# Attention on one core: three buffers for the q and k parts, splits in even blocks, the sync engine's program written out, one small sum by tensor_reduce

## The edit

The parts get a third buffer, and pair n uses buffer n modulo 3; the load of its parts waits for the transposed scores of pair n-3. The splits of pair n and its low parts are made in the even block 2(n-2), its parts are loaded at the head of the odd block 2(n-2)+1. The sync engine's loop is written out, with constant addresses. The two halves of the softmax sums are joined by a tensor_reduce over a rearranged view, where a tensor_tensor added them. The semaphores' starting values, which shifted some counts, go. The rest of the diff renames arguments to fit.

```diff
@@ -660,10 +660,10 @@
...
-        BLOCKS = TURNS * NB
+        BLOCKS, PAIRS = TURNS * NB, TURNS * NB // 2
...
-        kq = [m.sb(f"kq{p}", [QK_ROWS, 2, 4, S], F16) for p in range(2)]
+        kq = [m.sb(f"kq{p}", [QK_ROWS, 2, 4, S], F16) for p in range(3)]
...
@@ -683,7 +683,7 @@
...
-        s_in, s_qk, s_v = m.sem("qk_in"), m.sems("qk_parts_in", 2), m.sems("v_in", 2)
+        s_in, s_qk, s_v = m.sem("qk_in"), m.sems("qk_parts_in", 3), m.sems("v_in", 2)
...
@@ -727,20 +727,26 @@
...
-            def load_raw(n, b, g):
-                wait_apart(sync, s_split, n * 4 + 4)
+            def load_raw(n):
+                b, g = n // G, n % G
+                if n > 0:
+                    wait_apart(sync, s_split, n * 4)
                 for o, src in enumerate((kT_s, qT_s)):
-                    sync.dma_start(raw[:, o:o + 1, :], src[bass.ds(b * P, P), bass.ds(g, 1), :]).then_inc(s_in, 16)
-
-            def load_parts(n, par):
-                wait_apart(sync, s_lo, n * 2 + 4)
+                    sync.dma_start(raw[:, o:o + 1, :], src[b * P:(b + 1) * P, g:g + 1, :]).then_inc(s_in, 16)
+
+            def load_parts(n):
+                par = n % 3
+                wait_apart(sync, s_lo, n * 2 + 2)
+                if n >= 3:
+                    wait_apart(sync, s_st, (n - 2) * 32)
...
+            def load_v(n):
+                b, g = n // G, n % G
+                sync.dma_start(v[n % 2][:, :, :], v_s[b * P:(b + 1) * P, :, g * P:(g + 1) * P]).then_inc(s_v[n % 2], 16)
...
@@ -765,93 +771,77 @@
...
-            def turn(i, first, last):
-                nxt, after = (i + 1) % TURNS, (i + 2) % TURNS
-                for t in range(NB):
-                    blk = i * NB + t
-                    if t == 2 and not last:
-                        wait_apart(sync, s_st, i * (16 * NB) + 32)
-                        load_parts(i * 2 + 2, 0)
-                        load_raw(i * 2 + 3, nxt // 2, (nxt % 2) * 2 + 1)
-                        wait_apart(sync, s_pv, blk * 4 + 2)
-                        load_v(0, nxt // 2, (nxt % 2) * 2)
-                    spread_sums(blk)
-                    if t == 1 and not first:
-                        store_oT(i - 1, 1, blk + 2)
-                    if t == 3:
-                        store_oT(i, 0, blk + 2)
-                    if last and t < NB - 1:
-                        load_max_rows(blk + 1, by_dve[place[blk, "maxima"]], (t + 1) % NB // 2, (t + 1) % 2)
-                    if not last:
-                        load_max_rows(blk + 1, i * (NB * 33) + by_dve[place[t, "maxima"]], (t + 1) % NB // 2, (t + 1) % 2)
-                    store_recips(blk)
...
-                if not last:
-                    wait_apart(sync, s_st, i * (16 * NB) + 16 * NB)
-                    load_parts(i * 2 + 3, 1)
-                    load_raw(i * 2 + 4, after // 2, (after % 2) * 2)
-                    wait_apart(sync, s_pv, i * (4 * NB) + 4 * NB + 2)
-                    load_v(1, nxt // 2, (nxt % 2) * 2 + 1)
-
-            turn(0, True, False)
-            with sync.Fori(1, TURNS - 1) as i:
-                turn(i, False, False)
-            turn(TURNS - 1, False, True)
...
+            for blk in range(BLOCKS):
+                n = blk // 2
+                if blk % 2 == 1 and n + 2 < PAIRS:
+                    load_parts(n + 2)
+                if blk % 2 == 1 and n + 3 < PAIRS:
+                    load_raw(n + 3)
+                spread_sums(blk)
+                if blk % 2 == 0 and 0 < n and n + 1 < PAIRS:
+                    wait_apart(sync, s_pv, blk * 4 + 2)
+                    load_v(n + 1)
+                if blk % 2 == 1 and n > 0:
+                    store_oT(n - 1, blk + 2)
+                if blk + 1 < BLOCKS:
+                    load_max_rows(blk + 1, place[blk, "maxima"])
+                store_recips(blk)
+                load_recips(blk)
+                store_first_sums(blk)
...
@@ -863,22 +853,20 @@
...
-                            if t % 2 == 1 and i + 1 < TURNS and (p, j) in ((2, 0), (3, 2)):
-                                low_part(i * 2 + (2 + t // 2), 0 if p == 2 else 1)
+            for blk in range(BLOCKS):
+                for p in range(4):
+                    for j in (0, 2):
+                        if j == 0 and p % 2 == 0 and blk + p > 0:
+                            pool.wait_ge(s_sum, blk * 2 + p // 2)
+                        pool.wait_ge(s_exp, blk * 16 + (p * 4 + j + 4))
+                        pool.tensor_tensor(pair_sum[:, p, j:j + 2, :], probT[:, p % 2, j:j + 2, 0, :], probT[:, p % 2, j:j + 2, 1, :],
+                                           ALU.add).then_inc(s_pre, 2)
+                        if blk % 2 == 0 and blk // 2 + 2 < PAIRS and (p, j) in ((2, 0), (3, 2)):
+                            low_part(blk // 2 + 2, 0 if p == 2 else 1)
...
@@ -926,7 +914,7 @@
...
-                dve.tensor_tensor(all_sums[:, :], some_sums[:, 0, :], some_sums[:, 1, :], ALU.add).then_inc(s_added, 1)
+                dve.tensor_reduce(all_sums[:, :], some_sums.rearrange("p o c -> p c o"), axis=AX.X, op=ALU.add).then_inc(s_added, 1)
...
@@ -980,36 +965,34 @@
...
-                            if t % 2 == 1 and j == 1 and i + 1 < TURNS:
-                                n, q = i * 2 + (2 + t // 2), t // 2
-                                if p == 0:
-                                    act.wait_ge(s_in, n * 32 + 32)
-                                    act.wait_ge(s_lo, n * 2 + 2)
-                                    act.wait_ge(s_qk[1 - q], (i + 1 + q) * (12 * 16))
-                                    act.sem_inc(s_mark, 1)
-                                split(n, p // 2, p % 2)
+                        n = blk // 2 + 2
+                        if blk % 2 == 0 and j == 1 and n < PAIRS:
+                            if p == 0:
+                                act.wait_ge(s_in, n * 32 + 32)
+                                act.wait_ge(s_lo, n * 2)
+                                act.wait_ge(s_qk[(n - 1) % 3], ((n - 1) // 3 + 1) * (12 * 16))
+                                act.sem_inc(s_mark, 1)
+                            split(n, p // 2, p % 2)
...
@@ -1027,11 +1010,11 @@
...
-            def make_scores(u, t, j, n):
-
-                par, qt, half = t // 2 % 2, n // 2, n % 2
+            def make_scores(u, blk, j, n):
+
+                par, qt, half = blk // 2 % 3, n // 2, n % 2
...
@@ -1082,40 +1065,37 @@
...
-                        needed = blk + 1 + p // 2 < BLOCKS
-                        if needed and p == 2 and t == 0:
-                            pe.wait_ge(s_qk[1], i * (12 * 16) + 12 * 16)
-                        if needed and p == 2 and t == 2:
-                            pe.wait_ge(s_qk[0], i * (12 * 16) + 24 * 16)
+                    ahead, n = blk + 1 + p // 2, blk // 2 + 1
+                    needed = ahead < BLOCKS
+                    if needed and p == 2 and blk % 2 == 0:
+                        pe.wait_ge(s_qk[n % 3], (n // 3 + 1) * (12 * 16))
...
```

More of the change, by code:

```diff
@@ L740, in load_parts @@
                                        hi_lo[j * HD:(j + 1) * HD, k_part:q_part + 1:q_part - k_part, :]).then_inc(s_qk[par], 16)
-            def load_v(par, b, g):
-                sync.dma_start(v[par][:, :, :], v_s[bass.ds(b * P, P), :, bass.ds(g * P, P)]).then_inc(s_v[par], 16)
+            def load_v(n):
+                b, g = n // G, n % G
+                sync.dma_start(v[n % 2][:, :, :], v_s[b * P:(b + 1) * P, :, g * P:(g + 1) * P]).then_inc(s_v[n % 2], 16)
             def spread_sums(blk):
@@ L766, in load_recips, with load_max_rows @@
                 sync.dma_start(recip[:, :], recip_s.unsqueeze(1).broadcast_to([4, HD, CH])).then_inc(s_rb, 16)
-            def load_max_rows(batch, done, par, half):
-                wait_apart(sync, s_red, done)
+            def load_max_rows(blk, u):
+                wait_apart(sync, s_red, by_dve[u])
                 sync.dma_start(rows_s.rearrange("r (a c) -> a r c", c=P), max_rows[:, :, :]).then_inc(s_md, 16)
-                wait_apart(sync, s_md, batch * 16 + 16)
-                sync.dma_start(kq[par][QK:QK + 2, 1, :, half * CH:(half + 1) * CH], rows_s.rearrange("r (j c) -> r j c", c=CH)).then_inc(s_mr, 16)
@@ L775, in store_oT @@
-            def store_oT(i, par, done):
-                wait_apart(sync, s_out, done)
[L777 to L787, removed]
@@ L788, in _, with store_oT @@
-            load_raw(2, 0, 2)
-            load_max_rows(0, 33, 0, 0)
+                wait_apart(sync, s_md, blk * 16 + 16)
+                sync.dma_start(kq[blk // 2 % 3][QK:QK + 2, 1, :, blk % 2 * CH:(blk % 2 + 1) * CH],
+                               rows_s.rearrange("r (j c) -> r j c", c=CH)).then_inc(s_mr, 16)
+            def store_oT(n, done):
+                b, g = n // G, n % G
+                wait_apart(sync, s_out, done)
+                sync.dma_start(oT_s[b * P:(b + 1) * P, g:g + 1, :], oT[:, n % 2:n % 2 + 1, :]).then_inc(s_o[n % 2], 16)
@@ L790, in _ @@
+            for n in range(2):
+                load_raw(n)
```

(147 more changed lines are left out.)

## The computation

```python
def _L0_xattn_ref(q, k, v, Wq, bq, Wk, bk, Wv, bv, Wo, bo, use_causal_mask):
    ...
    qh = _split_heads(q @ Wq + bq, B)
    kh = _split_heads(k @ Wk + bk, B)
    vh = _split_heads(v @ Wv + bv, B)
    logits = jnp.einsum('bhqd,bhkd->bhqk', qh, kh) / jnp.sqrt(jnp.asarray(PROJ_DIM, jnp.float32))
    if use_causal_mask:
        tril = jnp.tril(jnp.ones((S, S), dtype=logits.dtype))
        logits = logits + jnp.log(tril * 1e-09 + 1e-09)
    attn = jax.nn.softmax(logits, axis=-1)
    out = jnp.einsum('bhqk,bhkd->bhqd', attn, vh)
    ...
```

## Baseline

| | before |
|---|---|
| time, median of 3 | 3634.07 us |
| the profiled execution's own time | 3636.28 us |
| its span | 3634.5 us |
| granted TensorE clock, mean | 0.975 |
| PE busy | 3416.4 us (94%) |
| DVE busy | 2542.5 us (70%) |
| ACT busy | 2150.0 us (59%) |
| POOL busy | 1657.3 us (46%) |
| DMA queue q1 | 205340 packets, 442.82 MB, 37.0% of 16 engines |

### Its profile

One profiled execution on the slowest core, in us unless ns is written; L12 is line 12 of the kernel. 1 busy time (PEld: TensorE's weight loads), 2 busy tenths in 40 slices (PEclk: granted clock), 3 DMA queues, 4 the chain that ended last, 5 costly groups with the idle time before them and its releaser, 6 DMA issues. The chain is left out here.

```text
span 3634.5 us, 55525 instructions
## 1 busy us (share of the span) xinstructions
PE 3416.4 (94%) x19242; PEld 1385.1 (38%) x19242; DVE 2542.5 (70%) x4050; ACT 2150.0 (59%) x2525; POOL 1657.3 (46%) x810
## 2 busy tenths in 40 slices
PE   6999996999999999999999999978869999899999
PEld 3444442333333333333333333324434444344444
DVE  7777774777777777777777777736854444477775
ACT  3444442676776776666767667655645555466664
POOL 0000001687877878778778788766641111100000
PEclk9999997999999999999999999998989999999999
DMA  5445444123323223232232332317864445566653
GB/s 195 162 167 179 162 154 126 52 61 87 81 69 89 68 78 92 59 88 78 73 87 66 81 92 61 87 33 279 302 219 185 185 185 200 205 257 236 244 212 115
DMA packets 218568, 495.42 MB, mean 136 GB/s; under 512 B 46320, under 2 KB 80240, under 8 KB 191608
## 3 DMA queue, kind: packets, MB, share of 16 engines
q1 hardware_dynamic: 205340, 442.82, 37.0%
q10 hardware_dynamic: 13056, 50.33, 3.4%
HBM read 256.08 MB, written 186.67 MB: 122 GB/s over the span
## 5 line engine op out<-in xcount | busy, mean ns | idle before, releaser
L908 DVE TENSOR_REDUCE p_half_max<-p_scores 128x1 f32<-128x512 f32 x2048 | 1283.3, 683 | 390.3 <-PE p_scores L1034 375.3
L874 POOL TENSOR_TENSOR p_pair_sum<-p_probT 128x1024 f32<-128x1024 f32 x512 | 1206.1, 2361 | 400.9 <-ACT p_probT L1000 400.9
L1000 ACT ACTIVATE p_probT<-p_scoresT 128x1024 f32<-128x1024 f32 x1024 | 1011.5, 1022 | 376.9 <-PE p_scoresT L1053 242.8
L1034 PE MATMUL p_scores<-p_kq 96*128 96x512 f16 x2048 | 705.8, 388 | 62.2 <-DMA p_kq<-p_hi_lo 54.2
L1053 PE MATMUL p_scoresT<-p_kq 106*128 106x512 f16 x2048 | 644.2, 381 | 5.5 <-ACT p_probT L1000 5.3
L1062 PE MATMUL p_acc<-p_probT,p_v 128*32 128x512 f32 x4112 | 507.7, 600 | 0.0
L1034 PEld LDWEIGHTS p_scores<-p_kq 96*128 96x128 f16 x2048 | 191.0, 97 | 643.6 <-DVE p_half_max L908 357.6
L1473 PE MATMUL p_acc<-p_hi,all_win 128*128 128x512 f16 x1024 | 389.7, 381 | 12.2 <-POOL p_lo L1378 12.2
L1473 PE MATMUL p_acc<-p_lo,all_win 128*128 128x512 f16 x1024 | 389.6, 380 | 0.0
L1424 DVE TENSOR_REDUCE p_high<-p_g 128x1 f32<-128x2048 f32 x64 | 146.3, 2286 | 246.6 <-ACT p_g L1455 246.6
L1455 ACT ACTIVATE p_g<-p_acc,p_b_in,p_alpha 128x512 f32<-128x512 f32 x256 | 193.7, 776 | 174.1 <-PE p_acc L1473 174.0
(11 more groups left out here) (187 smaller groups left out, 4339.3 us busy)
## 6 DMA issues: line engine op xcount, KB each, us to landing
h_s<-p_g SPq DMA_DIRECT2D x64, 1024.0 KB, 3.9
p_h<-h_s SPq DMA_DIRECT2D x64, 1024.0 KB, 8.2
p_kq<-p_hi_lo SPq DMA_DIRECT2D x384, 128.0 KB, 2.4
p_x<-x SPq DMA_DIRECT2D x33, 1024.0 KB, 8.6
p_oT<-oT_s SPq DMA_DIRECT2D x36, 512.0 KB, 4.4
p_raw<-xnT_s SPq DMA_DIRECT2D x17, 1024.0 KB, 6.8
p_raw<-kT_s SPq DMA_DIRECT2D x33, 512.0 KB, 4.6
p_raw<-qT_s SPq DMA_DIRECT2D x33, 512.0 KB, 5.6
```

Of the source, the lines that this page charges most:

```text
L874: pool.tensor_tensor(pair_sum[:, p, j:j + 2, :], probT[:, p % 2, j:j + 2, 0, :], probT[:, p % 2, j:j + 2, 1, :], ALU.add).then_inc(s_pre, 2)
L908: dve.tensor_reduce(half_max[:, par, j * 4 + n // 2, n % 2:n % 2 + 1], scores[:, u % 3, :], axis=AX.X, op=ALU.max, negate=True).then_inc(s ...
L1000: act.activation(probT[:, p % 2, j, :, :], scoresT[:, j % 2, :, :], ACT.Exp).then_inc(s_exp, 1)
L1034: pe.matmul(scores[:, u % 3, :], kq[par][0:QK, 1, j, (t % 2 * 4 + qt) * P:(t % 2 * 4 + qt + 1) * P], kq[par][0:QK, 0, j, half * CH:(half + ...
```

## Measured

Change in run time: -1.5%.

The kernel after takes 3579.25 us, the median of four runs (3576.38 to 3582.29), against 3634.48 us before: 0.9847 of the time, with an interval from 0.983 to 0.9864, or 55 us less. The profiled execution has a span of 3578.8 us where that of before has 3634.5. The prediction said 3600 us and a range from 3590 to 3618: the direction was right, the size too small.

The account below looks back on a forecast made before the run. The prediction took TensorE, busy 292.04 of 300 us, to set the end, so only its idle time could be won. Its terms, -34.8 - 2 + 2 + 1 = about -34 us, gave 3600 us, range 3590 to 3618.

Parts of the forecast that it names:

- the waits for the parts: TensorE in attend, waiting for q and k parts: 30 waits, 1.16 us each, should vanish, -34.8 us.
- What had held the loads back: Parts were said to load only after the buffer's last reader, half a block before TensorE wants them.
- the time that TensorE lost behind VectorE: Freed VectorE time was called nearly all off the path, as TensorE waits only 8.0 us for VectorE: -2 us.
- the mean of 644 ns: Softmax sum on VectorE: tensor_reduce 186 ns against tensor_tensor 644, freeing some 0.46 us per block, 29 us over 64 blocks.
- GpSimd's low parts in the faster half block: Second half of even blocks: GpSimd's 13.7 us of work about fills TensorE's half block, and engines no longer catch up: +2 us.
- The two fill loads of the third buffer: Start of the kernel: two more fill loads, counted with the sync engine's written-out program, about +1 us.
- The writing out of the sync engine's program: Sync engine: its written-out program, counted together with the two fill loads, about +1 us.
- The feared way to a slower time: Odd blocks: part loads ahead of sums delay the queue, TensorE waits about 2 us in 30 pairs: +60, 3660 us; slower 0.04.

## Looking back

### Why the prediction missed: the direction was right, two terms were too small

**The main cause of the gain, the waits for the parts, was named, and its size forecast to within 2 us.** The prediction took 34.8 us for 30 waits of TensorE from the idle time in the profile. They all went, and by the starts of successive matmuls they cost 36.8 us. With the splits, low parts and part loads alone moved back, and the third buffer kept, the time rose from 3579.25 to 3626.35 us, and all the waits were there again: the earlier start of the part loads is worth 47 us of the 55, its side effects on the clock with it.

**What had held the loads back was put wrongly.** The prediction said that the parts were loaded only after the buffer's last reader. In the kernel before, that reader was done 6.6 us before GpSimd had made the low parts (the f16 remainders of q and k that are loaded with the rest), in each of 30 pairs, and the loads started 0.1 us after the low parts: the data was late, not the room. With three buffers and late low parts the kernel took 3626.35 us, no better than with two buffers and the same reduce (3622.14), and all the waits were there. So the third buffer gives nothing by itself; the gain comes from making the parts earlier. Whether the third buffer is needed at all stays open, since no run made the low parts earlier with two. An estimate from the rows says that it might not be: the twelve loads landed 9.5 to 11.4 us after the first issue, and TensorE was ready for the parts 15.8 us after the last reader, so loads that started at the reader would have landed 4 to 6 us before TensorE wanted them. That the waits were forecast to vanish, and did, was right for another reason than the one given.

**The failed step: the time that TensorE lost behind VectorE was taken as nearly nothing, -2 us, and was 13.4.** The prediction took the small sum, and so the tensor_reduce, as off the path. Put alone into the kernel before, the tensor_reduce made 3622.14 us of 3634, and TensorE's matmuls behind VectorE came 12.1 us earlier. The gain is not the reduce's alone in the whole change, though. With the tensor_tensor put back alone into the kernel after, the time was 3584.73 us, 5.5 more than 3579.25, and TensorE lost 0.4 us at the places where it had lost 13.4, and 4.9 at others. The low parts, moved into the even blocks, had already taken most of that loss away: GpSimd's instruction beside the sum is then a low part, which ends 0.4 us after the sum starts. So the reduce is worth 12 us as the first step and 5.5 as the last, behind the 49 us of all the rest (from 3633.95 to 3584.73).

In the prediction two readings went wrong. First, the mean of 644 ns was taken as the price in every block. It mixes 0.20 us in most odd blocks (the second of a pair's two) with a median of 1.14 in even ones, since the instruction, with two inputs in SBUF, ends only when GpSimd's instruction beside it ends. And the even blocks are those in which TensorE has no diagonal products in the last of a block's four steps, which is probably why VectorE has less slack there: 1.14 us there cost TensorE 0.43 us a block, while 1.6 us in the odd blocks, with the tensor_tensor put back into the kernel after, cost 0.17. A minimum and a median beside the mean would have shown it. The Trainium skill says the same in "SBUF — State Buffer", section "SBUF: two separate sides": VectorE with two SBUF inputs and a GpSimd instruction that reads SBUF lock a shared pair of ports for a whole instruction, and the other blocks. The trace agrees: 1453.90 and 1453.88 us are the two ends.

Second, the idle time in the profile, 8.0 us for TensorE behind VectorE, was read as the most that could be won. It is counted from the modelled end of a matmul, 0.38 us after its start, while the next can start sooner; so each short wait shows too little. The usual one behind VectorE showed 0.20 us where the start to start grew by 0.29. The 33 waits that showed 8.0 us cost 11.2, and at 29 more places 0.07 to 0.08 us each were lost, 2.2 us in all, without any idle time in the profile. The 30 waits for the parts showed 0.07 us too little each, which is the step from 34.8 to 36.8 us.

**A term was missing: the clock.** After some waits of about 2 us TensorE's granted clock fell to half for several us. From 700 to 2350 us that cost 6.8 us before and nothing after. Not every such wait did it: one that cost 1.95 us, start to start (up to 885.6 us), was followed by the half clock, and one of 2.26 us (up to 1782.3 us) left it at 1.00. "TensorE: Matmul & The Clock Gate" in the Trainium skill, Part 1, has a gate with two levels, full and half, that follows how busy TensorE has been. The rows agree on the two levels, with 0.50 over one window of 4 us and matmuls that follow each other after 0.43 us in place of 0.22.

**The terms against the gain.** GpSimd's low parts in the faster half block were given +2 us and cost nothing that can be seen: TensorE is busy 299.89 of 300 us, with GpSimd at 244.81. They helped instead, as the run with the tensor_tensor put back shows. The two fill loads of the third buffer were given +1, together with the sync engine's program, and the start cost 2.3 us: the first pair's last part landed 12.6 us after its first issue where it had been 9.7, and the first scores started 2.3 us later. In the three kernels with three buffers they started at 616.0 to 617.6 us, in the two with two buffers at 614.2 and 614.9; that the fill loads are the reason was not tried by itself. The writing out of the sync engine's program shows in nothing: twelve part loads take 7.8 us to issue in most pairs of either kernel. The feared way to a slower time, the queue being late for the sums, did not come: VectorE's wait for the sums' DMA was 9.0 us before and 1.3 after, from 1300 to 2200 us.

The sum with the measured terms is -36.8 for the waits, -13.4 for VectorE, -6.8 for the clock and +2.3 for the start, -54.7 of the -55.7 us between the two profiled executions (3634.5 and 3578.8). Against the predicted -34 us, 11 of the missing 21 us are the term for VectorE and 7 the clock.

### What to carry to other kernels

When one engine is busy for 97% of a stretch, measure its waits from start to start, position by position in the loop, and not by the idle time alone: here that turned 8.0 us into 13.4, and showed that they all stood in two neighbouring places in every second block. Look at the spread behind a mean before calling an instruction cheap, above all for a VectorE instruction with two SBUF inputs beside a busy GpSimd; one input with a rearranged view did the same sum in 0.18 us. And where a load waits for two things, its data and its room, find out from the trace which comes last, and by how much, before buying room: here the data came 6.6 us after the room.

### What the runs showed of the hardware

- A tensor_tensor of 16 elements per partition on VectorE took 0.176 us alone, 1.61 us beside a GpSimd tensor_tensor of 2.37 us that had started 0.8 us earlier, and at most 2.05 us in the kernel before, beside one that had started 0.33 us earlier. A tensor_reduce over the same 32 values took 0.17 to 0.19 us in every block, most of them with a GpSimd tensor_tensor beside it.
- A wait of TensorE of 2.09 us was followed by 4 us at a granted clock of 0.57, and so cost about 1.7 us more than its length (0.43 of 4 us). The kernel after, without such waits, had 1.00 in every 4 us from 700 to 2350 us.
